# Gate products of 21 expert steps as three rounded products, with the rounding parts made on ScalarE and VectorE

## The edit

From step 3 on the gate half of `gate_up` uses float32r operands. `xThi` is `xT` rounded to float32r and `xTlo` the rounded rest; `ghi` and `glo` are the same for the step's gate weights. ScalarE writes the rounded copy of the weights (`split_hi`), VectorE the difference (`split_lo`), both three steps ahead, into 4 buffers. The gate sum is then xTlo * ghi + xThi * glo + xThi * ghi, that is 12 float32r calls instead of 4 float32 calls. The up half and the down products stay as they were.

```diff
--- before.py
+++ after.py
@@ -41,6 +41,9 @@
 TW = SB * L
 NRAW = 8
 LASTS = STEPS - 2
+FIRST = 3
+AHEAD = 3
+NSPLIT = 4
 NPAIR = DS // 2
 NB = 4
 HID = 1024
@@ -164,6 +167,10 @@
         rsm = sb("rsm", [P, 4, NT])
         raw = sb("raw", [P, NRAW, SW])
         act = work[:, 0:3]
+        xThi = sb("xThi", [P, KD, L], F32R)
+        xTlo = sb("xTlo", [P, KD, L], F32R)
+        ghi = sb("ghi", [P, NSPLIT, KD, SB * P], F32R)
+        glo = sb("glo", [P, NSPLIT, KD, SB * P], F32R)
         combB = work[:, 3].rearrange("p (i t) -> p i t", i=2)
 
         taprow = sb("taprow", [1, DC + 1, DI])[:].rearrange("p c d -> p (c d)")
@@ -222,6 +229,9 @@
 
         def raw_of(s):
             return raw[:, s % NRAW]
+
+        def gates_of(s):
+            return raw_of(s)[:, 0:GUW].rearrange("p (k g f) -> p k g f", k=KD, g=2)[:, :, 0]
 
         in_bank, xp_bank, dt_bank, sum_bank = ((0, 1), (5, 7)), (2, 7), (3, 5), (7, COMB, COMB)
         block = ctx.enter_context(nc.Block())
@@ -503,6 +513,14 @@
 
             act_e.wait_ge(sm("xT_ready"), 1)
             A(xT.rearrange("p k t -> p (k t)"), bank(6), ACT.Copy).then_inc(sm("xT_copied"), 1)
+            A(xThi[:].rearrange("p k t -> p (k t)"), bank(6), ACT.Copy).then_inc(sm("xhi_ready"), 1)
+
+            def split_hi(s):
+
+                act_e.wait_ge(sm(f"ld_raw{s % NRAW}"), 16 * (s // NRAW + 1))
+                if s >= FIRST + NSPLIT:
+                    act_e.wait_ge(sm("gu_ready"), s - NSPLIT + 1)
+                A(ghi[:, s % NSPLIT], gates_of(s), ACT.Copy).then_inc(sm("hi_done"), 1)
 
             def pick_experts(c):
 
@@ -542,12 +560,16 @@
             A(combT[:], PS[:, COMB, 0:L], ACT.Copy).then_inc(sm("combT_ready"), 1)
             tanh_gate(1)
             comb_copy(0)
+            split_hi(FIRST)
             copy_BC1(0)
             exp_dA(1, 0)
+            split_hi(FIRST + 1)
             exp_dA(1, 1)
             for s in range(2, STEPS):
                 c, j = divmod(s, CSTEPS)
                 tanh_gate(s)
+                if s + AHEAD < STEPS:
+                    split_hi(s + AHEAD)
                 if j == 0:
                     copy_BC1(c)
                     exp_dA(1, 2 * c)
@@ -758,11 +780,16 @@
                 if s >= 2:
                     pe.wait_ge(sm("umul_done"), s - 1)
                 w4 = raw_of(s)[:, 0:GUW].rearrange("p (k g f) -> p k g f", k=KD, g=2)
+                if s >= FIRST:
+                    pe.wait_ge(sm("lo_done"), s - FIRST + 1)
+                    hi, lo = ghi[:, s % NSPLIT], glo[:, s % NSPLIT]
                 for g in halves:
+                    products = ((xT, w4[:, :, g]),) if g or s < FIRST else ((xTlo, hi), (xThi, lo), (xThi, hi))
                     for b in range(SB):
-                        for k in range(KD):
-                            ins = pe.matmul(PS[:, 2 * g + s % 2, b * L:(b + 1) * L], w4[:, k, g, b * P:(b + 1) * P], xT[:, k, :],
-                                            start=(k == 0), stop=(k == KD - 1))
+                        for n, (xw, w) in enumerate(products):
+                            for k in range(KD):
+                                ins = pe.matmul(PS[:, 2 * g + s % 2, b * L:(b + 1) * L], w[:, k, b * P:(b + 1) * P], xw[:, k, :],
+                                                start=(n == 0 and k == 0), stop=(n == len(products) - 1 and k == KD - 1))
                 if 1 in halves:
                     ins.then_inc(sm("gu_ready"), 1)
 
@@ -798,6 +825,7 @@
                 ins = pe.transpose(PS[:, COMB, j * P:(j + 1) * P], comb2[:, j], ident)
             ins.then_inc(sm("combT_turned"), 1)
 
+            pe.wait_ge(sm("xlo_ready"), 1)
             gate_up(2, halves=(0,))
             pe.wait_ge(sm("combT_ready"), 1)
             spread_comb(0)
@@ -1088,6 +1116,11 @@
                     v.tensor_tensor(av, av, combB[:, (NCH - 1) % 2:(NCH - 1) % 2 + 1, :].broadcast_to([P, SB, L]), ALU.mult
                                     ).then_inc(sm("wmul_last"), 1)
 
+            def split_lo(s):
+
+                v.wait_ge(sm("hi_done"), s - FIRST + 1)
+                v.tensor_tensor(glo[:, s % NSPLIT], gates_of(s), ghi[:, s % NSPLIT].bitcast(F32), ALU.subtract).then_inc(sm("lo_done"), 1)
+
             def cmul1(m):
 
                 v.wait_ge(sm("scan_done"), DS + 2 * m + 2)
@@ -1106,16 +1139,22 @@
                                        op0=ALU.is_gt, op1=ALU.min).then_inc(sm("wq_done"), 1)
 
 
+            v.wait_ge(sm("xhi_ready"), 1)
+            v.tensor_tensor(xTlo[:].rearrange("p k t -> p (k t)"), bank(6), xThi[:].rearrange("p k t -> p (k t)").bitcast(F32), ALU.subtract).then_inc(sm("xlo_ready"), 1)
             route()
             gate(0)
             weight_scale(0)
             split_bc(1)
             gate(1)
+            split_lo(FIRST)
             scan(1, 0)
+            split_lo(FIRST + 1)
             for s in range(2, STEPS + 1):
                 c, j = divmod(s, CSTEPS)
                 if s < STEPS:
                     gate(s)
+                if s + AHEAD < STEPS:
+                    split_lo(s + AHEAD)
                 if s == STEPS:
                     cmul1(c - 1)
                 if s == STEPS:
```

## The computation

```python
def _L0_ffn_ref(hidden_states, gate_weight, gate_up_weights, down_weights):
    # T tokens x 256; E = 64 experts, I = 96, top 8
    logits = x @ gate_weight.T
    probs = softmax(logits); routing_weights, selected_experts = top_k(probs, 8)
    combine = ...                        # T x E, normalized weights
    def body(acc, ws):
        wgu, wd, we = ws
        gu = x @ wgu                     # 256 -> 2 * 96, float32
        gate, up = jnp.split(gu, 2, axis=-1)
        act = jax.nn.silu(gate) * up
        return (acc + we[:, None] * (act @ wd), None)
```

## The kernel as it stood

| what | us |
|---|---|
| median of 3 runs | 222.76 (222.62 to 222.88) |
| the profiled execution's own time | 221.36 |
| its span on the slowest core (core 5) | 219.6 |
| TensorE busy, multiply | 202.1 (92%) |
| VectorE busy | 149.9 (68%) |
| GpSimd busy | 102.0 (46%) |
| ScalarE busy | 98.2 (45%) |
| expert steps, from the first gate product to the last down product | 64.6 to 193.9 |

### Profiler output for the unedited kernel

How to read it: one execution, slowest core, us unless ns; L and a number is a source line. 1 busy time by engine, 2 the same in 40 slices (tenths; PEclk the granted TensorE clock), 3 DMA queues, 4 the chain that set the end, 5 groups by cost and what they waited for, 6 DMA issues and landing times.

```text
span 219.6 us, 2841 instructions; the slowest of 8 cores (216.2 to 219.6 us)
## 1 busy us (share of the span) xinstructions
PE 202.1 (92%) x1015; PEld 166.4 (76%) x1015; DVE 149.9 (68%) x243; ACT 98.2 (45%) x200; POOL 102.0 (46%) x83
## 2 busy tenths in 40 slices
PE   5996889776799999999999999999999999998894
PEld 4864467553688888888888888888888888876682
DVE  0667699598659487576848749549549548787883
ACT  3529696798321734235453153152245332525231
POOL 1010666399010495564654654655655658050300
PEclk9999659999999999999999999999999999999999
DMA  5999960000000038544444456444440000000000
GB/s 136 236 307 340 349 247 3 0 0 0 3 0 0 0 130 319 177 143 143 146 143 145 143 221 260 143 145 143 143 146 0 0 0 3 0 0 0 0 3 25
DMA packets 4928, 23.84 MB, mean 109 GB/s; under 512 B 809, under 2 KB 937, under 8 KB 4530
## 3 DMA queue, kind: packets, MB, share of 16 engines
q1 hardware_dynamic: 4914, 23.66, 32.0%
HBM read 23.53 MB, written 0.13 MB: 108 GB/s over the span
## 4 chain that ended last, share of the span: by engine, by line
PE 76%; ACT 9%; DVE 6%; POOL 3%; issue 2%; DMA 2%; POOLq 1%; DVEq 0%; ACTq 0%
PE banks L764 38%; PE banks L779 19%; PE banks L682 4%; ACT banks L424 2%; PE banks L604 2%; DMA pa<-in_pa 2%; PE banks L634 1%; PE banks L626 1%; ACT BCs L405 1%; PE banks L646 1%; PE banks L612 1%; POOL dBu L288 1%; PE banks L619 1%; PE banks L671 1%; PE banks L640 1%
## 5 line engine op out<-in xcount | busy, mean ns | idle before, releaser
L764 PE MATMUL banks<-zt,raw 128*128 128x256 f32 x384 | 87.1, 380 | 0.0
L764 PEld LDWEIGHTS banks<-zt,raw 128*128 128x128 f32 x384 | 72.1, 190 | 9.3
L327 POOL TENSOR_TENSOR work<-work 128x512 f32<-128x512 f32 x22 | 37.7, 1711 | 53.8 <-DVE work L1080 53.8
L288 POOL TENSOR_TENSOR dBu<-du,BCs 128x512 f32<-128x512 f32 x31 | 43.3, 1406 | 16.8 <-ACT BCs L405 16.7
L779 PE MATMUL banks<-raw,work 128*128 128x256 f32 x192 | 45.0, 379 | 0.0
L1079 DVE SCALAR_TENSOR_TENSOR work<-work,banks 128x512 f32<-128x512 f32 x24 | 16.5, 686 | 38.2 <-ACT work L532 38.2
L532 ACT ACTIVATE work<-banks 128x512 f32<-128x512 f32 x24 | 14.3, 597 | 62.9 <-PE banks L764 62.9
L779 PEld LDWEIGHTS banks<-raw,work 128*128 128x128 f32 x192 | 36.4, 190 | 5.0
L977 DVE TENSOR_TENSOR_SCAN hs<-dA,dBu 128x512 f32<-128x512 f32 x16 | 21.5, 1345 | 2.6 <-POOL dBu L288 2.6
L977 DVE TENSOR_TENSOR_SCAN hs<-banks,dBu 128x512 f32<-128x512 f32 x16 | 19.5, 1218 | 4.5 <-ACT banks L424 2.6
L682 PE MATMUL banks<-prod,pb 128*128 128x256 f32 x64 | 18.2, 416 | 2.7 <-DVE prod L989 2.7
(11 more groups left out here) (209 smaller groups left out, 206.6 us busy)
## 6 DMA issues: line engine op xcount, KB each, us to landing
raw<-in_experts SPq DMA_DIRECT2D x24, 768.0 KB, 5.0
stage<-in_wffn SPq DMA_DIRECT2D x3, 1024.0 KB, 9.1
pb<-in_pb SPq DMA_DIRECT2D x1, 489.5 KB, 5.8
pb<-in_pb SPq DMA_DIRECT2D x1, 360.0 KB, 4.2
pa<-in_pa SPq DMA_DIRECT2D x1, 306.5 KB, 3.6
hadw<-in_pb SPq DMA_DIRECT2D x1, 256.0 KB, 6.6
out<-u SPq DMA_DIRECT2D x1, 128.0 KB, 1.7
onehot<-in_identb SPq DMA_DIRECT2D x3, 2.0 KB, 3.2
```

Source lines behind the costliest of these rows:

```text
L288: pool.tensor_tensor(dBu[:, n % NB], du[ly], Bs[:, m % 2, k % 2:k % 2 + 1, :].broadcast_to([P, NH, L]), ALU.mult).then_inc(sm("bmul_done"), 1)
L327: pool.tensor_tensor(av, av, combB[:, c % 2:c % 2 + 1, :].broadcast_to([P, SB, L]), ALU.mult).then_inc(sm("wmul_done"), 1)
L764: ins = pe.matmul(PS[:, 2 * g + s % 2, b * L:(b + 1) * L], w4[:, k, g, b * P:(b + 1) * P], xT[:, k, :], start=(k == 0), stop=(k == KD - 1))
```

## Expected

The prediction took TensorE to bound the expert steps: 222.8 us, less 7.6 for a gate half 0.36 us shorter in 21 steps, plus 0.9 for waits and the token split, gives 216.1 us, range 213.3 to 220.0.

## Measured

Faster: a run takes 3.6% less time than it did.

The changed kernel takes 215.68 us (median of 4 runs, 214.37 to 217.81) against 222.82 us before (4 runs). The ratio is 0.9636, with a 95% interval of 0.9532 to 0.974, so 2.6 to 4.7% less. The profiled execution took 215.46 us with a span of 213.7 us on its slowest core, core 2.

The account below looks back on a forecast made before the run.

Parts of the forecast that it names:

- TensorE is the bound where the change acts: Expert steps: TensorE's gate and up products, 3.45 us a step, and down products, 1.73 us, run without a gap.
- The price of a float32r call: Gate half of the expert steps: calls start 0.113 us apart, so twelve take 1.36 us, at worst 1.6.
- VectorE comes close to being the bound: Expert steps: a VectorE step of 4.9 us against a TensorE step of about 4.8 plus 0.2 us.
- 0.8 us of waits in the dense steps: Dense expert steps: 0.8 us taken off the gain for waits, though slack between gate and down products should absorb them.
- 0.1 us for the split of the tokens ahead of routing: Ahead of routing: the extra split of the tokens was expected to cost 0.1 us.
- The sum: Whole kernel: 222.8 - 7.6 + 0.9 = 216.1 us, range 213.3 to 220.0.
- The way to a slower kernel: Expert steps: subtractions queue behind GpSimd, VectorE step 5.5 us, TensorE waits for bank reads, about 226 us; chance of slower 0.08.

## Review

### Why the prediction was right, and which step missed

The main cause of the measured outcome: TensorE bounds the expert steps before and after, and a step's gate and up products take it 3.16 us instead of 3.45, in 21 steps. On cores at the full granted clock the stretch of all expert steps fell from 129.1 to 122.9 us. With the new vector work left in place and only the float32 products put back, the time was that of the kernel before (ratio 1.0004, 0.9969 to 1.0039). With the twelve float32r calls in place and the subtraction taken out of VectorE instead, the steps lasted 122.9 us, as in the changed kernel. So the rest of the change neither costs nor brings anything that can be seen.

- **TensorE is the bound where the change acts.** Right. Gate, up and down products follow each other without a gap, in both kernels.
- **The price of a float32r call.** The prediction took 0.113 us, from counting how many calls of 0.28 us touch a window of 0.40 us in the last stage: six, so 0.68 / 6. It measured 0.119. This was the step that was mis-sized: the gate half takes 1.43 us and not 1.36, a step gains 0.29 us and not 0.36, and 21 steps gain 6.1 us and not 7.6. The count was read too finely. A window of the same width over the new calls, in the kernel after, gives the same six:

```profile
98.14:98.54 0.40, 0.40 (x6) 0.40 (x5) 1.00 0.00 0
```

  Six calls that touch it have starts within 0.68 us, and that allows any spacing from 0.68 / 7 = 0.097 to 0.68 / 5 = 0.136 us. The other bound in the prediction, 16 starts within 2.0 us with waits in between, gave 0.133 at worst. The lesson for a term that is multiplied by 12 x 21 = 252: write down both bounds of such a count, or count over a longer stretch. A float32 call of the same shape takes 0.431 us here, so a float32r call costs 0.28 of it, and three of them 0.83.
- **VectorE comes close to being the bound.** Right. The prediction made a VectorE step 4.9 us against 5.0 for TensorE. TensorE's step is 5.05 us in the changed kernel (75.90 to 91.06 us on core 4 for three steps), and VectorE was busy 51.6 us of the 52 from 78 to 130 us. How near it was shows in kernels that make TensorE faster still, with the product of the rounded tokens and the small part of the weights left out (eight calls a step, which gives TensorE a step of 4.57 us). Without the subtraction their steps lasted 112.8 us, with it 118.4. Where the making of ternary weights, which is VectorE's too, falls in every second step, VectorE then set the pace: nine subtractions in a row lie 4.94 us apart on average (81.94 to 121.47 us). Where it falls in every third step, the ten from 121.47 to 162.49 are 4.56 apart, and TensorE was busy 30.0 of the 30 us from 130 to 160. So the predicted 4.9 us holds for the first third of the steps; for the rest it was too high, as VectorE kept up with 4.56 there, though its busy share was 99% there too.
- **0.8 us of waits in the dense steps.** The prediction added this for TensorE waiting in the steps in which VectorE has most to do. Too careful: there were no waits. With three products and no subtraction the steps lasted 122.9 us, as with it, and each step's gate products started within 0.02 us of the same time after the first gate product.
- **0.1 us for the split of the tokens ahead of routing.** It cost nothing that can be seen. VectorE used to sit idle for 1.06 us ahead of the first operation of routing, waiting for the logits; now `xTlo`, the small part of the tokens, is made in that time. The timelines of the kernel before and of the kernel after:

```profile
64.78 0.29 DVE L1054 TENSOR_REDUCE rsm<-banks 128x2 f32<-128x128 f32 x1 [1.06 <-PE banks L751]
```

```profile
62.35 1.00 PE L773 MATMUL banks<-pb,zt 128*128 128x64 f32 x8
...
62.66 0.69 DVE L1143 TENSOR_TENSOR xTlo<-banks,xThi 128x512 fp32r<-128x512 f32 x1 [0.32 <-ACT xThi L516]
...
63.39 0.29 DVE L1082 TENSOR_REDUCE rsm<-banks 128x2 f32<-128x128 f32 x1
```

  The logits end at 63.35 and so does the split.
- **The sum.** 216.1 us was forecast and 215.68 measured. That the two are so near is partly luck: 1.5 us too much gain and 0.9 us too much cost stood against each other, and with both put right the sum is 216.7 us. Of the 7.1 us between the medians the steps account for 6.2; the rest is less than the interval of the ratio (2.3 us to either side). For the profiled executions the traces show where the difference lies. Their slowest cores differ by 5.9 us in span: 1.4 us because the one after entered the steps at 63.36 us and the one before at 64.74, 4.5 in the steps (129.1 to 124.6, with the 1.7 us that the low clock of the one after cost), nothing behind them (25.7 us in both). The entry varies by more than this among the cores of one kernel, from 61.3 to 64.7 us before and from 59.8 to 63.9 after, so the 1.4 us is not the change's doing as far as is known.
- **The way to a slower kernel**, every subtraction queued behind a GpSimd operation and a VectorE step of 5.5 us, did not occur. VectorE and GpSimd share a port: next to a product of GpSimd a scan takes 2.28 us instead of 1.22. But the middle one of the 21 subtractions lasts 0.684 us and all average 0.765, so hardly any had to queue. The subtraction comes right behind `gate` (VectorE's silu(gate) * up, L1107 and L1108), which GpSimd's product waits for too, and starts before that product. The timeline of the kernel after:

```profile
120.22 0.69 DVE L1108 TENSOR_TENSOR work<-work,banks 128x512 f32<-128x512 f32 x1
120.82 0.69 DVE L1122 TENSOR_TENSOR glo<-raw,ghi 128x512 fp32r<-128x512 f32 x1
...
121.05 1.60 POOL L337 TENSOR_TENSOR work<-work 128x512 f32<-128x512 f32 x1 [2.41 <-DVE work L1108]
...
121.72 2.01 DVE L1005 TENSOR_TENSOR_SCAN hs<-dA,dBu 128x512 f32<-128x512 f32 x1
```

  GpSimd's product is the one that waits (1.60 us instead of 1.27), and then the scan waits for the product (2.01 instead of 1.22). The kernel's 16 scans from SBUF averaged 1.35 us before and 2.14 after. They can delay the next `gate`, but TensorE had no gap in the steps, so it did not wait for that.

The Trainium skill, page "FP8 and Floating Point Precision", section "TensorE Precision Notes", says that true float32 goes through the array in four passes, high and low parts each with each, and that reduced-precision float32 is read cut to a shorter format. The traces agree roughly for the rate: a float32 call takes 0.431 us and a float32r call 0.119, somewhat more than a quarter. The four passes themselves do not show, as a float32 call leaves two records of a multiplication. By that page the change drops one of four products, low with low, and pays 3 x 0.119 us for the others.

The page "SBUF — State Buffer" of the Trainium skill, section "SBUF: two separate sides", says that a VectorE operation with two SBUF inputs and a GpSimd operation that reads SBUF exclude each other for a whole instruction. The traces here agree: next to GpSimd most scans take 2.2 to 2.3 us instead of 1.22, while `gate`, which reads PSUM, stays at 0.69.

### What to carry to other kernels

Where TensorE is the bound and the operands are float32, three float32r products of rounded parts were 17% cheaper here than one float32 product (0.36 against 0.431 us for 128 x 128 by 256), provided that another engine can make the parts in time. Two would be 45% cheaper, but they leave the small part of the weights out of the result. An engine that is busy 99% of a stretch cost nothing here, as the engine that sets the pace never waited for it; read that from the idle time ahead of the bounding engine's instructions, not from the share. A share near 100% does not say how far the limit is: waits for the port count as busy, and with four calls less a step the same 99% cost 3.8 us in nine steps and nothing in the next eleven. In all, 5.6 of some 10 us of that gain were lost to VectorE.

### What the runs showed of the hardware

- The weight loads of the float32r calls do not show as a limit: each lasts 0.19 us, but they overlap, and calls with a load each follow at 0.119 us. Why this is 0.119 and not the 0.108 of a quarter float32 call was not tried.
- The clock of TensorE: in the profiled execution of the changed kernel four cores of one die were granted 0.81 to 0.83 on average from 71.0 to 77.5 us, which no core was in the profile of before (1.00 in the steps). What the engine did there was the same, float32 products without a gap. From 78 to 130 us all of them had 1.00 again. It cost core 2, with a second such stretch at 132.5 to 135.5 us, 1.7 us. Whether the change has a part in it stays open; the profiles of the four other kernels show 1.00 throughout the steps on every core.
- The entry into the expert steps: on core 5 of the kernel before the granted clock was 0.57 on average from 22 to 34 us (0.50 from 24 to 34 us, so the low slices of that profile are the fifth and sixth of the 40), on core 2 of the kernel after 0.72. In the six profiles cores enter the steps from 59.5 us (mean granted clock 0.97 in the first 60 us) to 66.1 us (0.86). This spread is as large as the gain of the change, and none of it lies in the steps.
